# A denser MLP schedule inside the edge loop of layer 0 of a two-layer graph network

## The chip, the cores and the metric

The kernel runs on one core of one Trainium2 chip. The metric is the device time of one execution in microseconds (us); lower is better. The kernel before takes 2063.71 us, the median of three runs (2061.44 to 2063.91). A TensorE clock of 1.0 in a table means the full 2.4 GHz, 0.5 means 1.2 GHz.

## What is computed

Two layers work on 3125 nodes with 256 features. Each layer adds a graph attention (GNN) and a linear attention block ("mix") to the nodes, and then a mixture-of-experts block. The change lies in layer 0, in the stage that computes these two lines together:

```
xn = _layernorm(x, axis=-1)
x = x + _L0_gnn_ref(xn, ...) + _L0_mix_ref(xn[None], ...)[0]
```

The GNN part has 50000 edges, sorted by their destination:

```
h = x @ Wv + bv;  q = h @ wq + bq;  k = h @ wk + bk
e = q[src] + k[dst];  c = jnp.where(e > 0, e, NEG_SLOPE * e)
ex = exp(c - segment_max(c, dst)[dst])
out = segment_sum(h[src] * (ex / segment_sum(ex, dst)[dst])[:, None], dst)
```

The mix part ends, for every row, with two layernorms around an MLP with an exact gelu:

```
x1 = layer_norm(t + x, ln1_g, ln1_b)
h = gelu(x1 @ W1.T + b1, approximate=False)
y = h @ W2.T + b2
return layer_norm(y + x1, ln2_g, ln2_b)
```

## The kernel before, in words

The stage is `score_mix_sum_layer0`. Its edge work is cut into 83 groups of 5 steps of 128 edges. One group needs five indirect gathers on POOL (source rows by index, line 1733), one set of five distance tiles and one of five weighted one-hot tiles on ACT (`distances`, L1744, and `weigh`, L1757), five summing matmuls on PE (`total`, L2269), and five additions on DVE (`add`, L1980 and L1982). Chunks of four groups share a softmax step: scores, segment maxima by scans on DVE, `exps` on ACT (L1836), `weight_cols` on PE (L2252), `weights` on DVE (up to L1952).

All engines run the same written-out order of 89 slots, s = 0 to 88. In slot s PE sums group s - 6, and ACT weighs group s - 5. The node-tile work of the mix block (25 tiles of 128 rows) is woven in by half slots: u = 2s and u = 2s + 1. The order inside one slot, in words:

- PE: `total` 0, `mix_a(2s)`, `total` 1, `mix_b(2s)`, `total` 2, `mix_a(2s+1)`, `total` 3, `weight_cols` if a chunk ended in slot s - 1, `mix_b(2s+1)`, `total` 4, destination keys of group s + 1.
- ACT: `weigh(s-5)`, `mix(2s)`, `distances(s-4)`, `exps` if a chunk ended in slot s - 1, `mix(2s+1)`. Chunks end in slots 3, 7, ... 75, 78, 80 and 82, so `exps` stands in slots 4, 8, ... 76, 79, 81 and 83.
- DVE: the five `add` of group s - 6 with `mix_a` and `mix_b` of both halves and the pieces of the softmax between them.
- POOL: gather (g, j) waits until sum j of group g - 10 is done (`gathered` has ten lanes).

Two waits fasten the engines to each other in every slot. `weigh(g)` waits for `ph["sums_psum"] >= 5*(g-1)`, as the weighted one-hots have two buffers; in slot s + 1 that is the end of `total` 4 of slot s. `total` needs the one-hots of its group, which ACT made one slot earlier.

The MLP stream of tile t is laid out by two lists: `begins[t]`, the half slot in which DVE makes x1 (`scale_x1` L2077, `shift_x1` L2086), and `finals[t]`, in which DVE applies the second layernorm (`final_a` L2106, `final_b` L2113). Counted from `begins[t]`, before the change: PE transposes x1 into `ps` bank 2 at +2 (L2378, `row_transposes`), ACT copies it out at +2 (`copy_row_T`, L1776), PE multiplies by W1 at +4 (`up`, L2337, bank 0), ACT applies gelu at +6 (`gelu`, L1810), PE multiplies by W2 at +8 (`down`, L2350, bank 3), DVE adds at +9 (`add_y`, L2094), DVE takes the moments at +10, and for every fifth tile ACT takes a square root at +12 (L1829). Counted from `finals[t]`: PE transposes the finished row into the same bank 2 at +2, ACT copies it at +2 (also L1776), and PE multiplies by the router's weights at +4 (`old_logits`, L2368).

Waits of this stream that matter: `up(t)` waits for `hidden >= t`, that is for gelu(t - 1), as bank 0 is single. `row_transposes` waits until the tiles transposed before it have been copied out of bank 2; in `mix_a(u)` the x1 tile stands first and the finished row second. `down(t)` waits for gelu(t) and for `add_y(t-1)`.

The list before puts tiles at steps of 2, 3, 2, 3 half slots:

```
begins = [MLP + 5 * t // 2 for t in range(NODE_TILES)]
finals = [begins[five[-1]] + 14 + (2 * j if five[-1] == NODE_TILES - 1 else 5 * j // 2)
          for five in fives for j in range(RING)]
```

With MLP = 78 this gives begins 78, 80, 83, 85, 88, 90, ... 138 and finals 102, 104, 107, 109, 112, 114, ... 149, 152, ... 160.

Of the kernel before, what the change touches and what calls it, by code (L numbers as in the profile page):

```python
# [28 lines left out]
NODE_TILES = -(-NODES // P)  # L29
# [1546 lines left out]
def score_mix_sum_layer0(nc, S, A):  # L1576
# [13 lines left out]
    PROJECT, QUERY, MLP = -EARLY, 21, 78  # L1590
    with Phase(nc, "score_mix_sum") as ph:
# [48 lines left out]
        def tile(u, begin, every=1):  # L1640
            t = (u - begin) // every
            return t if (u - begin) % every == 0 and 0 <= t < NODE_TILES else None

        def parts(c):
# [1 line left out]
            n = min(sizes[c], LANES - h)  # L1646
            return [(g, h, n), (g + n, 0, sizes[c] - n)][:1 if n == sizes[c] else 2]

        begins = [MLP + 5 * t // 2 for t in range(NODE_TILES)]
        fives = [range(k, k + RING) for k in range(0, NODE_TILES, RING)]  # L1650
        finals = [begins[five[-1]] + 14 + (2 * j if five[-1] == NODE_TILES - 1 else 5 * j // 2)
                  for five in fives for j in range(RING)]

        def row_of(u, later, starts=begins):
            return starts.index(u - later) if u - later in starts else None
# [81 lines left out]
        def _(act):  # L1737
# [24 lines left out]
            def copy_T(t, name, used):  # L1762
                if t is None:
                    return
                act.wait_ge(ph[name + "_psum"], t + 1)
                if t >= 2:
                    act.wait_ge(ph[used], t - 1)
                a.activation(xT[:, t % 2, :, :], halves(ps[:, 2, 0:D]), ACT.Copy).then_inc(ph[name + "_ready"], 1)

            def copy_row_T(t, half, name, used):  # L1770
                if t is None:
                    return
                act.wait_ge(ph[name + "_psum"], t + 1)
                if t:
                    act.wait_ge(ph[used], t)
                a.activation(xT[:, half, :, :], halves(ps[:, 2, 0:D]), ACT.Copy).then_inc(ph[name + "_ready"], 1)  # L1776

            def kv_features(t):
                if t is None:
                    return  # L1780
                act.wait_ge(ph["kv_psum"], t + 1)
                if t >= 2:
                    act.wait_ge(ph["k_feature"], t - 1)
                    act.wait_ge(ph["kv_used"], t - 1)
                a.activation(neg[:, t % 2, :], ps[:, t % 2, 0:D], ACT.Relu, scale=-1.0).then_inc(ph["k_neg"], 1)
                a.activation(vf[:, t % 2, :, 0:P], halves(ps[:, t % 2, D:2 * D]), ACT.Copy).then_inc(ph["v_feature"], 1)
                act.wait_ge(ph["k_neg"], t + 1)
                a.activation(neg[:, t % 2, :], neg[:, t % 2, :], ACT.Exp, scale=-1.0).then_inc(ph["k_exp"], 1)
# [11 lines left out]
            def gelu(t):  # L1800
                if t is None:
                    return
                act.wait_ge(ph["h_psum"], t + 1)
                if t >= 2:
                    act.wait_ge(ph["y_psum"], t - 1)
                else:
                    act.wait_ge(ph["b1_shifted"], 1)
                    act.wait_ge(ph["q_feature"], NODE_TILES)
                for m in range(2):
                    ins = a.activation(hT[:, t % 2, m, :], ps[:, 0, m * P:(m + 1) * P], ACT.Gelu, bias=b1[:, m:m + 1])  # L1810
                ins.then_inc(ph["hidden"], 1)

            def mix(u):
                copy_T(tile(u, PROJECT), "fT", "kv_psum")
                kv_features(tile(u, PROJECT + 1))
                if u == QUERY:
                    act.wait_ge(ph["kv_used"], NODE_TILES)
                copy_T(tile(u, QUERY, 2), "qT", "q_psum")
                q_features(tile(u, QUERY + 1, 2))
                if u == MLP - 2:  # L1820
                    act.wait_ge(ph["eps_done"], 1)
                    a.activation(rstd[:, :], rstd[:, :], ACT.Sqrt).then_inc(ph["sqrt_done"], 1)
                copy_row_T(row_of(u, 2), 0, "xT", "h_psum")
                copy_row_T(row_of(u, 2, finals), 1, "oT", "old_psum")
                gelu(row_of(u, 6))
                k = five_of(u, 12)
                if k is not None:
                    act.wait_ge(ph["eps_done2"], k + 1)
                    a.activation(S.ln2_rstd[:, k * RING:(k + 1) * RING], S.ln2_rstd[:, k * RING:(k + 1) * RING], ACT.Sqrt  # L1829
                                 ).then_inc(ph["sqrt_done2"], 1)  # L1830
# [21 lines left out]
        def _(dve):  # L1852
# [236 lines left out]
            def add_y(t):  # L2089
                if t is None:  # L2090
                    return
                dve.wait_ge(ph["y_psum"], t + 1)
                own.wait()
                v.tensor_tensor(S.QF[:, t, :], ps[:, 3, 0:D], xr[:, t % 4, :], ALU.add).then_inc(ph["y_done"], 1)  # L2094
# [40 lines left out]
            def mix_b(u):  # L2135
                old_x(tile(u, PROJECT + 4))
                if u == QUERY - 1:
                    kv_blocks()
                attend(tile(u, QUERY + 4, 2))
                statistics(tile(u, QUERY + 5, 2))  # L2140
                moments(tile(u, QUERY + 6, 2), mv)
                shift_x1(row_of(u, 0))
                add_y(row_of(u, 9))
                moments(row_of(u, 10), S.ln2_mv)
                final_b(row_of(u, 0, finals))

# [78 lines left out]
        def _(pe):  # L2225
# [101 lines left out]
            def up(t):  # L2327
                if t is None:
                    return
                pe.wait_ge(ph["xT_ready"], t + 1)  # L2330
                if t:
                    pe.wait_ge(ph["hidden"], t)
                else:
                    pe.wait_ge(ph["q_feature"], NODE_TILES)
                for m in range(2):
                    for c in range(2):
                        ins = mm(ps[:, 0, m * P:(m + 1) * P], W1[:, c, m * P:(m + 1) * P], xT[:, 0, c, :],  # L2337
                                 start=c == 0, stop=c == 1)
                ins.then_inc(ph["h_psum"], 1)

            def down(t):
                if t is None:
                    return
                pe.wait_ge(ph["hidden"], t + 1)
                if t:
                    pe.wait_ge(ph["y_done"], t)
                else:
                    pe.wait_ge(ph["b1_shifted"], 1)
                for c in range(2):
                    ins = mm(ps[:, 3, 0:D], hT[:, t % 2, c, :], W2[:, c, :], start=c == 0, stop=c == 1)  # L2350
                ins.then_inc(ph["y_psum"], 1)
# [10 lines left out]
            def old_logits(t, s):  # L2362
                if t is None:
                    return
                pe.wait_ge(ph["oT_ready"], t + 1)
                pe.wait_ge(ph["k_summed"], sum(e <= s for e in ended))
                for c in range(2):
                    ins = mm(ps[:, 4, OLD + t * E0:OLD + (t + 1) * E0], xT[:, 1, c, :], Wr[:, c, :],  # L2368
                             start=c == 0, stop=c == 1)
                ins.then_inc(ph["old_psum"], 1)  # L2370
# [10 lines left out]
            def mix_a(u):  # L2381
                t = tile(u, PROJECT)
                if t is not None:
                    transposes(t, S.QF[:, t, :], "fT")
                t = tile(u, QUERY, 2)
                if t is not None:
                    if t == 0:
                        pe.wait_ge(ph["fT_ready"], NODE_TILES)
                    transposes(t, S.QF[:, t, :], "qT")
                if u == MLP + 3:  # L2390
                    b1_shift()
                n, n_old = rows_T_at(u)
                t = row_of(u, 2)
                if t is not None:
                    pe.wait_ge(ph["qT_ready"], NODE_TILES)
                    pe.wait_ge(ph["x1_ready"], t + 1)
                    row_transposes(xr[:, t % 4, :], "xT", n - 1, n_old)
                t = row_of(u, 2, finals)
                if t is not None:
                    pe.wait_ge(ph["old_ready"], t + 1)  # L2400
                    row_transposes(S.X[:, t, :], "oT", n, n_old)
                kv_sums(tile(u, PROJECT + 3))
                numerators(tile(u, QUERY + 3, 2))
                down(row_of(u, 8))

            def mix_b(u):
                project_kv(tile(u, PROJECT + 1))
                query(tile(u, QUERY + 1, 2))
                up(row_of(u, 4))
                old_logits(row_of(u, 4, finals), u // 2)  # L2410

            same = sum(n == CHUNK for n in sizes)
            mm(ps[:, 5, 0:same], S.ones[0:1, :], S.relX[0:1, 0:same * STEPS_C:STEPS_C], start=True, stop=True)
# [973 lines left out]
```

## Time and profile before

| | us |
|---|---|
| median of three runs | 2063.71 |
| profiled execution | 2061.85 |
| span of its trace | 2060.1 |
| slots 14 to 29, query stream (175.9 to 272.4, borders by DVE's first `add`) | 6.03 each |
| slots 41 to 50, MLP stream alone (338.9 to 408.9) | 7.00 each |
| slots 51 to 64, MLP stream and finished rows (408.9 to 511.6) | 7.34 each |
| slots 65 to 81 (511.6 to 617.7) | 6.24 each |
| slots 82 to 88 to the stage's end (617.7 to 646.7) | 29.0 in all |

In the other rows a slot's border is the start of its `weigh` on ACT. The stage is one of a row of stages; what it takes longer or shorter passes on to the end, since the next stage starts with all of the edge sums. Engine names: PE is TensorE's matmuls, PEld its weight loads, ACT ScalarE, DVE VectorE, POOL GpSimd.

### The profile page before, as it was taken

Reading aid. Unit: us, or ns where it says so; the run is one execution under the profiler, and the core shown is the slowest. Engines: PE = TensorE matmul, PEld = TensorE weight load, DVE = VectorE, ACT = ScalarE, POOL = GpSimd, SP = SyncE. Lnnn points to the kernel's source line nnn. Section 1 sums busy time; section 2 is a strip of 40 time slices with the busy share of each in tenths; the row PEclk is TensorE's granted clock in tenths of the full one; section 3 lists DMA queues with packets and bytes.
Section 4 is the critical chain, followed back from the end, with each engine's and each line's share of the span. In section 5 each row is a group of like instructions: output and inputs, shape, how many; then the busy total and the mean of one; then the engine's idle time right before and its main releaser. Section 6 shows DMA issues by size and latency. Waiting matters only on the chain. (4 is left out here: it accounts for less than half of the span.)

```text
span 2060.1 us, 37579 instructions
## 1 busy us (share of the span) xinstructions
PE 1734.5 (84%) x9590; PEld 1425.9 (69%) x9591; DVE 1289.5 (63%) x4819; ACT 1117.3 (54%) x3149; POOL 956.3 (46%) x1074
## 2 busy tenths in 40 slices
PE   4789887777788379999999586999999999877898
PEld 3456665656655269999999465777777777657898
DVE  7568887667777811111111397999999999975411
ACT  3366667778775223333333252676777777655543
POOL 1757777766653421111111455776777777400000
PEclk8899999889989689999999799999999999978999
DMA  5635555544430655555555433554555555300000
GB/s 159 164 95 143 135 131 134 130 108 122 120 99 10 218 192 182 179 179 179 180 183 172 108 110 106 129 150 120 129 131 133 131 128 133 81 9 6 14 21 25
DMA packets 143568, 251.16 MB, mean 122 GB/s; under 512 B 36577, under 2 KB 98574, under 8 KB 143278
## 3 DMA queue, kind: packets, MB, share of 16 engines
q0 software_dynamic: 44976, 123.30, 23.2%
q1 hardware_dynamic: 89258, 118.28, 18.5%
q10 hardware_dynamic: 9172, 7.75, 1.1%
q8 instruction: 62, 1.02, 0.2%
q14 instruction: 100, 0.82, 0.1%
HBM read 228.38 MB, written 20.85 MB: 121 GB/s over the span
## 5 line engine op out<-in xcount | busy, mean ns | idle before, releaser
L2624 POOL DMA_INDIRECT _and_layer_el_of_sources<-el_table,src_by_step x416 | 396.4, 953 | 163.8 <-issue 95.0
L1733 POOL DMA_INDIRECT xn_of_sources<-h_table,src_by_step x410 | 392.7, 958 | 163.8 <-issue 92.6
L2269 PE MATMUL ps<-xn_of_sources,_mix_sum_weighted_onehot 128*128 128x257 f32 x830 | 280.5, 436 | 22.2 <-DVE edge_sums L1982 17.9
L3187 PE MATMUL ps<-_and_layer_el_of_sources,ance_and_weighted_onehot 128*128 128x257 f32 x832 | 256.9, 394 | 34.4 <-DVE xn_then_edge_sums L2983 31.4
L1067 ACT ACTIVATE experts_hidden_T<-ps,experts_g_b_b 128x128 f32<-128x128 f32 x448 | 128.0, 369 | 269.9 <-PE ps L1110 269.9
L3152 PE MATMUL ps<-combine_and_layer_er,e_and_layer_dst_onehot_T 128*128 x832 | 255.4, 391 | 20.5 <-DMA _and_layer_el_of_sources<-el_table,src_by_step 13.1
L1982 DVE TENSOR_TENSOR edge_sums<-edge_sums,ps 128x257 f32 x393 | 162.5, 413 | 104.3 <-PE ps L2269 79.7
L1110 PEld LDWEIGHTS ps<-experts_xe_T,experts_expert_w 128*128 128x128 f32 x1792 | 210.2, 193 | 7.1 <-DVE experts_xe_T L1033 3.0
L1110 PE MATMUL ps<-experts_xe_T,experts_expert_w 128*128 128x128 f32 x1792 | 210.8, 276 | 3.7 <-DVE experts_xe_T L1033 3.7
L1121 PE MATMUL ps<-expert_w,experts_hidden_T 128*128 x896 | 202.8, 379 | 0.8 <-DVE experts_y_rows L1041 0.8
L3187 PEld LDWEIGHTS ps<-_and_layer_el_of_sources,ance_and_weighted_onehot 128*128 128x128 f32 x832 | 150.2, 192 | 72.2 <-DVE xn_then_edge_sums L2983 45.8
L3152 PEld LDWEIGHTS ps<-combine_and_layer_er,e_and_layer_dst_onehot_T 128*128 128x128 f32 x832 | 156.1, 193 | 59.7 <-issue 38.9
L1757 ACT ACTIVATE _mix_sum_weighted_onehot<-score_mix_sum_distance,weight_by_step,ore_mix_sum_minus_weight 128x128 f32<-128x128 f32 x382 | 155.7, 482 | 74.3 <-DVE weight_by_step L1952 37.0
L2269 PEld LDWEIGHTS ps<-xn_of_sources,_mix_sum_weighted_onehot 128*128 128x128 f32 x830 | 144.1, 208 | 66.7 <-DVE edge_sums L1982 46.9
L2983 DVE TENSOR_TENSOR xn_then_edge_sums<-xn_then_edge_sums,ps 128x257 f32 x394 | 164.0, 416 | 36.9 <-DVE and_layer_shifted_scores L2952 14.1
L1121 PEld LDWEIGHTS ps<-expert_w,experts_hidden_T 128*128 128x128 f32 x896 | 165.9, 190 | 21.4 <-issue 1.2
L2673 ACT ACTIVATE ance_and_weighted_onehot<-ance_and_weighted_onehot,d_layer_weights_of_chunk,e_and_layer_minus_weight 128x128 f32<-128x128 f32 x416 | 170.0, 480 | 17.9 <-issue 11.5
L2652 ACT ACTIVATE ps<-ps 128x512 f32<-128x512 f32 x208 | 120.2, 579 | 106.0 <-DVE ps L2871 95.0
L2879 DVE CUSTOM_DVE_ANT_0 ps<-ps,bine_and_layer_attn_rows 128x256 f32<-128x256 f32 x416 | 166.1, 440 | 0.6 <-ACT ps L2652 0.6
L1033 DVE TENSOR_SCALAR experts_xe_T<-ps,experts_g_b_b 128x128 f32<-128x128 f32 x112 | 40.8, 406 | 199.0 <-PE ps L1101 183.6
L1015 POOL COPY experts_node_idx<-node_of_slot 128x1 int32 x56 | 10.2, 182 | 286.1 <-PE ps L1101 284.2
L2660 ACT ACTIVATE ance_and_weighted_onehot<-iota_row,rel_by_step 128x128 f32<-128x128 f32 x416 | 131.5, 389 | 0.2
(472 smaller groups left out, 3166.5 us busy)
## 6 DMA issues: line engine op xcount, KB each, us to landing
experts_expert_w<-in_eW SPq DMA_DIRECT2D x56, 1024.0 KB, 5.0
bine_and_layer_rel_bcast<-rel_by_step_rows SPq DMA_DIRECT2D x104, 128.0 KB, 3.1
score_mix_sum_rel_bcast<-rel_by_step_rows SPq DMA_DIRECT2D x83, 160.0 KB, 3.1
expert_w<-in_eW SPq DMA_DIRECT2D x8, 1024.0 KB, 10.6
y_by_slot<-experts_y_rows ACTq DMA_DIRECT2D x56, 128.0 KB, 1.7
_and_layer_el_of_sources<-el_table,src_by_step POOLq DMA_INDIRECT x416, 2.9
xn_of_sources<-h_table,src_by_step POOLq DMA_INDIRECT x415, 2.9
h_table<-xn_and_x SPq DMA_DIRECT2D x5, 642.5 KB, 3.9
```

The source lines that it names most:

```text
L1110: ins = nc.tensor.matmul(S.ps[:, 2 + 2 * h + m // 4, (m % 4) * P:(m % 4 + 1) * P], W1[:, h, c, m * P:(m + 1) * P], xT[:, h, c, :], start=c ...
L1121: ins = nc.tensor.matmul(S.ps[:, 1, 0:D], hT[:, h, m, :], S.W2[:, bass.ds(e, 1), m, :].squeeze(1), start=m == 0, stop=m == HC - 1)
L1733: nc.gpsimd.indirect_dma_start(got[:, g % LANES, j, :], None, S.htab_dram, bass.IndirectOffsetOnAxis(ap=S.srcX[:, g * GROUP + j:g * GROUP ...
L1757: ins = a.activation(hotw[:, g % 2, j, :], far[:, g % 2, j, :], ACT.Relu, scale=minus[:, chunk_of[g] % 2, k:k + 1], bias=S.weightX[:, g * ...
L1982: ins = v.tensor_tensor(sums, sums, new, ALU.add)
L2269: mm(ps[:, sums_bank(m), 0:D + 1], hotw[:, g % 2, j, :], got[:, g % LANES, j, :], start=True, stop=True).then_inc(ph["sums_psum"], 1)
L2624: nc.gpsimd.indirect_dma_start(got[:, g % LANES, j, :], None, S.eltab_dram, bass.IndirectOffsetOnAxis(ap=S.srcX[:, g * FOUR + j:g * FOUR + ...
L2673: ins = a.activation(hotw[:, g % 2, j, :], far[:, j, :], ACT.Relu, scale=minus[:, chunk_of[g] % 2, k:k + 1], bias=weight_ring[:, chunk_of[ ...
L2879: ins = v.tensor_tensor_reduce(out=z_of(g, j), in0=z_of(g, j), in1=attn[:, :], scale=1.0, scalar=0.0, op0=ALU.mult, op1=ALU.add, accum_out ...
L2983: ins = v.tensor_tensor(sums, sums, new, ALU.add)
L3152: ins = mm(z_of(g, j), hot[:, g % 2, j * P:(j + 1) * P], er[:, bass.ds(blocks_of[g][j], 1), :].squeeze(1), start=True, stop=not by_pe)
L3187: mm(ps[:, sums_bank(m), 0:D + 1], hotw[:, g % 2, j, :], got[:, g % LANES, j, :], start=True, stop=True).then_inc(ph["sums_psum"], 1)
```

## The change

The step between tiles becomes two half slots throughout: begins 78, 80, 82, ... 126, and finals 100, 102, ... 148. The steps of a tile stand closer together: `up` at +3 for +4, gelu at +5 for +6, `down` at +6 for +8, `add_y` at +7 for +9, and `old_logits` at +3 for +4 after `finals`. In `mix(u)` on ACT gelu moves ahead of the two copies. The moments (+10), the square root (+12) and its neighbours keep their distances.

```diff
-        begins = [MLP + 5 * t // 2 for t in range(NODE_TILES)]
+        begins = [MLP + 2 * t for t in range(NODE_TILES)]
         fives = [range(k, k + RING) for k in range(0, NODE_TILES, RING)]
-        finals = [begins[five[-1]] + 14 + (2 * j if five[-1] == NODE_TILES - 1 else 5 * j // 2)
+        finals = [begins[five[-1]] + 14 + 2 * j
                   for five in fives for j in range(RING)]
...
+                gelu(row_of(u, 5))
                 copy_row_T(row_of(u, 2), 0, "xT", "h_psum")
                 copy_row_T(row_of(u, 2, finals), 1, "oT", "old_psum")
-                gelu(row_of(u, 6))
...
-                add_y(row_of(u, 9))
+                add_y(row_of(u, 7))
...
-                down(row_of(u, 8))
+                down(row_of(u, 6))
...
-                up(row_of(u, 4))
-                old_logits(row_of(u, 4, finals), u // 2)
+                up(row_of(u, 3))
+                old_logits(row_of(u, 3, finals), u // 2)
```

## Rows read from the trace of the kernel before

**Rows 1.** The page: span, busy time by engine, and the group of the gathers.

```profile
span 2060.1 us, 37579 instructions
...
PE 1734.5 (84%) x9590; PEld 1425.9 (69%) x9591; DVE 1289.5 (63%) x4819; ACT 1117.3 (54%) x3149; POOL 956.3 (46%) x1074
...
L1733 POOL DMA_INDIRECT xn_of_sources<-h_table,src_by_step x410 | 392.7, 958 | 163.8 <-issue 92.6
```

**Rows 2.** Busy time by stretch: slots 14-29, 41-50, 51-64, 65-81, 82-88.

```profile
core 0: us, PE busy (x) PEld busy (x) DVE busy (x) ACT busy (x) POOL busy (x), PEclk, DMA share, GB/s
175.90:272.40 96.50, 84.74 (x482) 63.07 (x482) 85.79 (x337) 62.03 (x181) 73.05 (x77) 0.98 0.54 139
338.90:408.90 70.00, 52.92 (x270) 41.60 (x268) 44.57 (x155) 51.80 (x134) 52.93 (x57) 0.85 0.51 130
408.90:511.60 102.70, 78.58 (x446) 61.93 (x447) 74.90 (x257) 77.45 (x202) 68.43 (x72) 0.89 0.43 116
511.60:617.70 106.10, 84.69 (x434) 62.81 (x432) 79.21 (x284) 77.99 (x214) 68.11 (x71) 0.90 0.42 110
617.70:646.70 29.00, 25.07 (x81) 13.83 (x81) 19.67 (x64) 19.80 (x56) 0.00 (x0) 0.88 0.00 1
```

**Rows 3.** Waits of POOL, 176 to 300 us: us, times, longest.

```profile
POOL xn_of_sources L1733 <- issue: 23.8, 78, 0.3
POOL xn_of_sources L1733 <- PE ps L2269: 6.4, 21, 0.3
```

**Rows 4.** Waits, 338.9 to 511.6 us: who waited for whom, us, times, longest.

```profile
POOL xn_of_sources L1733 <- PE ps L2269: 24.2, 38, 4.8
PE ps L2337 <- ACT score_mix_sum_neg_part L1810: 23.4, 13, 3.4
ACT _mix_sum_weighted_onehot L1757 <- DVE weight_by_step L1952: 11.7, 3, 4.8
```

**Rows 5.** Timeline of ACT, slot 54 and the next slot's start.

```profile
428.15 2.03 ACT L1757 ACTIVATE _mix_sum_weighted_onehot<-score_mix_sum_distance,weight_by_step,ore_mix_sum_minus_weight 128x128 f32<-128x128 f32 x5
430.09 1.55 ACT L1744 ACTIVATE score_mix_sum_distance<-iota_row,rel_by_step 128x128 f32<-128x128 f32 x5
431.55 0.36 ACT L1776 ACTIVATE score_mix_sum_row_T<-ps 128x256 f32<-128x256 f32 x1
431.81 0.60 ACT L1810 ACTIVATE score_mix_sum_neg_part<-ps,score_mix_sum_b 128x128 f32<-128x128 f32 x2
434.25 0.49 ACT L1757 ACTIVATE _mix_sum_weighted_onehot<-score_mix_sum_distance,weight_by_step,ore_mix_sum_minus_weight 128x128 f32<-128x128 f32 x1 [1.83 <-PE ps L2269]
```

**Rows 6.** Timeline of PE at the end of slot 54 (clock 1.0).

```profile
432.56 1.13 PE L2337 MATMUL ps<-score_mix_sum_row_T,score_mix_sum_w_qkv 128*128 128x128 f32 x8 [1.04 <-ACT score_mix_sum_neg_part L1810]
433.52 0.60 PE L2269 MATMUL ps<-xn_of_sources,_mix_sum_weighted_onehot 128*128 128x257 f32 x2
```

**Rows 7.** Timeline of ACT, slot 44, in which a chunk's exps stands.

```profile
356.30 2.03 ACT L1757 ACTIVATE _mix_sum_weighted_onehot<-score_mix_sum_distance,weight_by_step,ore_mix_sum_minus_weight 128x128 f32<-128x128 f32 x5
359.81 1.28 ACT L1836 ACT_TABLE_LOAD   x1
361.80 0.31 ACT L1836 ACTIVATE score_mix_sum_powers<-e_mix_sum_shifted_scores 20x129 f32<-20x129 f32 x1 [0.70 <-DVEq L1941]
362.12 1.28 ACT L1810 ACT_TABLE_LOAD   x1
363.42 0.63 ACT L1810 ACTIVATE score_mix_sum_neg_part<-ps,score_mix_sum_b 128x128 f32<-128x128 f32 x2
368.05 1.26 ACT L1757 ACTIVATE _mix_sum_weighted_onehot<-score_mix_sum_distance,weight_by_step,ore_mix_sum_minus_weight 128x128 f32<-128x128 f32 x3 [4.00 <-DVE weight_by_step L1952]
```

**Rows 8.** Timeline of PE at the end of slot 44.

```profile
364.19 2.04 PE L2337 MATMUL ps<-score_mix_sum_row_T,score_mix_sum_w_qkv 128*128 128x128 f32 x8 [1.59 <-ACT score_mix_sum_neg_part L1810]
366.03 1.07 PE L2269 MATMUL ps<-xn_of_sources,_mix_sum_weighted_onehot 128*128 128x257 f32 x2
```

**Rows 9.** Timeline of ACT, slot 60: first and last row of its span.

```profile
473.86 2.03 ACT L1757 ACTIVATE _mix_sum_weighted_onehot<-score_mix_sum_distance,weight_by_step,ore_mix_sum_minus_weight 128x128 f32<-128x128 f32 x5 [1.83 <-PE ps L2269]
482.25 0.88 ACT L1757 ACTIVATE _mix_sum_weighted_onehot<-score_mix_sum_distance,weight_by_step,ore_mix_sum_minus_weight 128x128 f32<-128x128 f32 x2 [0.36 <-issue]
```

**Rows 10.** Timeline, slot 53: a copy on ACT, and the transposes that waited.

```profile
424.02 0.36 ACT L1776 ACTIVATE score_mix_sum_row_T<-ps 128x256 f32<-128x256 f32 x1
424.52 0.41 PE L2378 MATMUL ps<-ident,score_mix_sum_x_ring 128*128 128x128 f32 x2 [0.95 <-ACT score_mix_sum_row_T L1776]
```

**Rows 11.** Timeline of PE, slot 55: router logits, then a sum.

```profile
438.44 0.51 PE L2368 MATMUL ps<-score_mix_sum_w_router,score_mix_sum_row_T 128*128 128x8 f32 x4
438.81 0.68 PE L2269 MATMUL ps<-xn_of_sources,_mix_sum_weighted_onehot 128*128 128x257 f32 x2
```

**Rows 12.** Timeline of ACT, slots 84 and 85, without node-tile work.

```profile
628.98 2.03 ACT L1757 ACTIVATE _mix_sum_weighted_onehot<-score_mix_sum_distance,weight_by_step,ore_mix_sum_minus_weight 128x128 f32<-128x128 f32 x5 [1.24 <-PE ps L2269]
632.51 2.03 ACT L1757 ACTIVATE _mix_sum_weighted_onehot<-score_mix_sum_distance,weight_by_step,ore_mix_sum_minus_weight 128x128 f32<-128x128 f32 x5
```

## The prediction

> **What bounds the kernel now.** I read the page first for the whole [rows 1]: no engine is busy throughout, PE leads with 84%. That is a mean over stages, so I went to busy time by stretch [rows 2]. The change touches only slots 39 to 82 of one stage. There POOL sets a floor: in the query stretch 16 slots take 96.5 us, 6.03 each, while POOL works back to back: a gather takes 958 ns [rows 1], and each of its pauses there is at most 0.3 us, whoever ends it [rows 3]. In slots 41 to 50 a slot takes 70.0 / 10 = 7.00 us, in 51 to 64 it takes 102.7 / 14 = 7.34 us, both above that floor, and in 65 to 81 it takes 106.1 / 17 = 6.24 us. No engine fills those 7.0 to 7.3 us (PE 77%, ACT 75%, DVE 73%, POOL 67% in slots 51 to 64), so a chain of short steps is the limit, not a load. The waits of that stretch name it [rows 4]: POOL stands idle 24.2 us behind PE's sums; PE waits 23.4 us, 13 times, for gelu before `up`; and ACT waits 11.7 us in three pieces for the weights of a chunk.
>
> The timelines show why. In slot 54 [rows 5, 6] `up` and the gelu that it waits for stand in the same odd half slot. The slot then is one serial chain: `weigh` starts at 428.15, the distances 1.94 us later, a copy 1.46 us after that, gelu 0.26 us later and lasting 0.60, then 0.15 us to the start of `up` on PE at 432.56, 0.96 to `total` 4, and 0.73 to the next `weigh`, which waited for just that sum. Sum: 1.94 + 1.46 + 0.26 + 0.60 + 0.15 + 0.96 + 0.73 = 6.10 us, with both engines taking turns. In slot 44 [rows 7, 8] the same chain also holds the chunk's `exps` and two table loads of 1.28 us, PE runs at the lower clock afterwards, and `weigh` waits another 4.00 us: 368.05 - 356.30 = 11.75 us. Slot 60 [rows 9] has the same exps, but its `up` comes a half slot later than the gelu, in slot 61: 482.25 - 473.86 = 8.39 us. So an `up` chained to a gelu in the same late half slot costs 3.4 us where a chunk's exps stands.
>
> **The change part by part.** First, where the chain falls. Before, a tile's `up` stands at begins + 4 and the previous tile's gelu at begins(previous) + 6. With steps of 2 and 3 the pair shares an odd half slot once in ten half slots (slots 44, 49, 54, 59, 64, 69), shares an even one once, where gelu runs before the distances, and lies apart in the other two cases. After, `up(t)` is at begins + 3 and gelu(t - 1) at begins(t) - 2 + 5, the same half slot, and as all begins are even it is odd in every case. So all of slots 41 to 64 are of the kind of slot 54. That is the step on which all hangs.
>
> Second, gelu ahead of the copies costs and gives nothing: gelu always falls in odd half slots and the copies (begins + 2, finals + 2) in even ones, so the two never meet.
>
> Third, bank 2. Before, the x1 transposes and those of a finished row never share a half slot. After, both stand in `mix_a` of one even half slot in slots 51 to 64. PE must wait until ACT has copied the x1 tile, and ACT copies only after `weigh`. Slot 53 shows the hop [rows 10]: transposes that waited for a copy begin 0.50 us after it begins. The chain of a slot with finished rows becomes: 1.94 to the first copy, 0.50 to the transposes, 0.38 for them and 0.18 back to ACT (the hop between gelu and `up` is 0.15), 0.26 for the second copy, 1.46 distances, 0.60 gelu, 0.15, 0.96 `up`, 0.37 router logits, which now stand between `up` and `total` 4 [rows 11], 0.73 to the next `weigh`: 7.53 us. That no such pair of transposes is in the trace of before leaves this term a bound: between 0.4 (all hidden) and 1.9 us (PE at the lower clock) over 6.10; I take 1.4, from the row of slot 53.
>
> Fourth, the sum over slots 41 to 50 (no finished rows). Ordinary slots 42, 43, 45, 46, 47, 50 at 6.2: 37.2. Slot 41 with gelu's first table load: 6.1 + 1.3 = 7.4. Chunk slots 44 and 48 at 11.75: 23.5. Slot 49 with the square root, whose two loads and 0.2 us of work stand ahead of gelu: 6.1 + 2.8 = 8.9. Together 77.0 against 70.0: +7.0 us. Were PE at full clock in the chunk slots, they would be shorter by (2.04 - 1.13) + (1.07 - 0.60) = 1.4 us each [rows 6, 8].
>
> Slots 51 to 64: eight ordinary ones at 7.5 are 60.0. Chunk slots 52, 56, 60 at 11.75 + 1.4 - 0.7 = 12.45, since exps in slot 44 already waited 0.70 us for DVE and the longer start fills that: 37.4. Slots 54 and 59 with the square root at 7.5 + 2.8: 20.6. Slot 64 has both: 12.45 + 1.5 = 14.0. Together 132.0 against 102.7: +29.3 us. Slot 65 so starts 36.3 us late, at 511.6 + 36.3 = 547.9.
>
> Fifth, what comes back. Slots 65 to 75 hold finished rows only and 76 to 81 nothing of the mix block, where before x1 tiles run until slot 73 and finished rows until slot 82. POOL is pinned by its lanes: at the start of slot 65 it may have issued group 68, so 14 groups remain, at 6.03 us 84 us, and the last chunk's scores in slot 82 need them. A bare slot costs 3.53 us [rows 12], one with exps more. Before, 65 to 81 took 106.1 for 17 slots at 6.24. I take 92: above POOL's 84, and near 5.4 a slot, the middle between a bare slot and slots with two tile streams, with four to five chunk slots near 8.4 [rows 9] and the rest near 4. That gives back 14.1 us. The ends 86 and 100 stay open. Slots 82 to 88 stay at 29.0, as nothing of the MLP stood there but one pair of router matmuls.
>
> Nothing else moves: but for a few table loads the instructions and DMAs are the same in number; the DMA triggers on SP and the gathers on POOL keep their order. DVE's work of a tile now bunches in even halves, about 2.5 us between its first and third additions, and hides behind PE's wait for the copy; without that cover it would be late for the chunk's scans by under 1 us in six slots, 5 us in all.
>
> Sum: + 7.0 + 29.3 - 14.1 = +22.2 us. Against the profiled execution, 2061.85 (span 2060.1), that is 2084.1; the median of the runs lies 1.9 us above that execution, and I forecast 2085.
>
> **A rule beside the trace.** In slot 44 a table load of 1.28 us is followed by its activation 1.30 us after the load's start [rows 7]. The Trainium skill, "ScalarE: Activation LUTs", section "What ACT_TABLE_LOAD costs", counts 1283 ns for the load and some 1380 ns more for a drain, about 2.66 us for each switch. By that figure the two loads of a chained chunk slot would cost an estimated 5.3 us rather than 2.6, and the rise would be larger by some tens of us; here the first part agrees with the row and the second does not show, so the sum goes without it.
>
> **The rivals.** (a) Faster. The stretch keeps its pace and the tail is shed: if slots 41 to 64 took their present mean of 7.2 us, the 14 us of the fifth step would come back whole, 2064 - 14 = 2050. For it speaks POOL's idle time of 24.2 us in that stretch [rows 4], which only a shorter MLP stream can return. Against it stands that every slot now has the chain. It decides at (172.7 + 14.1) / 24 = 7.8 us for the mean slot of 41 to 64: below that the kernel is faster, and my sum has 8.7.
>
> (b) No change: the bank 2 hop is mostly hidden (0.4 for 1.4 us, -14) and the chunk slots run at full clock (-8.4 over six); then +22.2 - 14 - 8.4 = 0, at 2064.
>
> (c) Slower still. PE now stands idle about 2 us for a copy and 1 us for gelu in each slot. The granted clock is 0.85 and 0.89 over the two stretches, so 20 to 30% of them at 1.2 GHz [rows 2]. At that level `up` and the sum behind it are 1.4 us longer [rows 6, 8], and all of it is on the chain now. Were half of the 18 other slots at the lower level, 9 x 1.4 = 13 us more, at 2098. The Trainium skill's page "TensorE: Matmul & The Clock Gate", section "HAM oscillation — how this bites in real kernels", says that repeated idle gaps bring the lower clock back each time; it would favour this case.
>
> That the change doesn't do what it says can be ruled out for the density (only the first two tiles keep their begins); for gelu's new place it holds, as said.
>
> **How the numbers follow.** The forecast with its bounds, 2070 to 2095: 0.68. Rival (c) beyond 2095: 0.13. Rival (b), up to 2070: 0.10. Rival (a): 0.09. About 0.2% (4 us) is what a measurement of this kernel can tell from no change. Within it, 2059.6 to 2067.8, I put 0.07; slower 0.84, with the part of (b) between 2068 and 2070; faster 0.09. The range reaches to parts of (b) and (c): 2066 to 2100.
>
> **What would show it.** In the profile after: PE waiting for gelu before `up` in nearly every one of slots 41 to 64, 25 us or more together, and `weigh` waiting for the sum behind it; a new wait of PE's transposes of `x` for the copy L1776, about 14 times 1 to 2 us; slots 41 to 50 near 7.7 us and 51 to 64 near 9.4; slots 65 to 81 near 5.4; POOL's wait for PE's sums grown by some 35 us before slot 65. The forecast is wrong if ordinary slots of 51 to 64 take under 7 us, or if `weigh` doesn't wait for the sum after a chained `up`.

## The result, and the profile after

The changed kernel takes 2099.53 us (median of four runs, 2099.10 to 2099.82) against 2063.0; the ratio on record is 1.0168, 95% interval 1.0142 to 1.0194 (the quotient of the two medians, 1.0177, lies inside it). It is slower by 36.5 us, on the side that was forecast, but 14.5 us above the forecast of 2085. It lies inside the range by only 0.5 us, and beyond 2095, in the part that the prediction had given to rival (c).

The page of the kernel after: span, busy time by engine, and the group of POOL's gathers.

```profile
span 2098.0 us, 37576 instructions
...
PE 1760.6 (84%) x9590; PEld 1443.8 (69%) x9591; DVE 1292.6 (62%) x4819; ACT 1115.5 (53%) x3148; POOL 958.1 (46%) x1074
...
L1733 POOL DMA_INDIRECT xn_of_sources<-h_table,src_by_step x410 | 393.6, 960 | 208.8 <-PE ps L2269 115.4
```

The work is the same: ACT and POOL are busy within 2 us of before. PE is busy 26.1 us longer with the same 9590 matmuls, as its mean granted clock fell from 0.933 to 0.924. POOL's idle time before a gather grew from 163.8 to 208.8 us [rows 1]. Busy time by stretch, for slots 41 to 50, 51 to 64, 65 to 81 and 82 to the stage's end; the columns are those of [rows 2]:

```profile
342.00:420.10 78.10, 56.47 (x294) 44.41 (x292) 46.31 (x155) 52.91 (x140) 52.63 (x55) 0.86 0.43 115
420.10:563.60 143.50, 102.82 (x509) 82.69 (x509) 85.14 (x286) 84.26 (x216) 67.92 (x72) 0.78 0.32 83
563.60:657.10 93.50, 76.65 (x346) 53.36 (x344) 71.12 (x255) 68.53 (x192) 67.74 (x71) 0.84 0.49 124
657.10:686.60 29.50, 25.21 (x77) 13.44 (x77) 19.51 (x63) 19.80 (x56) 0.00 (x0) 0.88 0.00 1
```

| | before | after | measured | forecast |
|---|---|---|---|---|
| up to slot 41 | 338.9 | 342.0 | +3.1 | 0 |
| slots 41 to 50 | 70.0 | 78.1 | +8.1 | +7.0 |
| slots 51 to 64 | 102.7 | 143.5 | +40.8 | +29.3 |
| slots 65 to 81 | 106.1 | 93.5 | -12.6 | -14.1 |
| slot 82 to the stage's end | 29.0 | 29.5 | +0.5 | 0 |

The sum is +39.9 us, and the later stages take 2.0 us less: +37.9 in the span. Most of the 3.1 us ahead of slot 41 (some 2 us) comes from slots that the change doesn't touch; slot 40, into which the first `up` moved, took 9.28 us for 8.11.

The waits of 342.0 to 563.6 us (who waited for whom, total, times, longest):

```profile
POOL xn_of_sources L1733 <- PE ps L2269: 75.8, 43, 4.8
ACT _mix_sum_weighted_onehot L1757 <- PE ps L2269: 46.7, 18, 4.0
PE ps L2337 <- ACT score_mix_sum_neg_part L1810: 30.1, 19, 4.4
ACT _mix_sum_weighted_onehot L1757 <- DVE weight_by_step L1952: 25.8, 6, 4.9
PE ps L2378 <- issue: 20.3, 13, 1.7
```

`up` waits for gelu in 19 of the 24 slots, where it waited 13 times before; all six chunk slots now end in a wait of `weigh` for the weights, where three did [rows 4]; and the waits of the transposes L2378 are new. The profile puts 13 of these down to "issue" and one more, of 1.6 us, to the copy by name; in slot 51 below the transposes start 0.50 us after the copy. POOL's wait for PE's sums grew from 24.2 to 75.8 us, by 51.6 us where some 35 were forecast: POOL follows, it doesn't lead.

The timeline of ACT in slot 43 of the kernel after is the chain of [rows 5], now in a slot that had no such chain before:

```profile
356.97 2.03 ACT L1757 ACTIVATE _mix_sum_weighted_onehot<-score_mix_sum_distance,weight_by_step,ore_mix_sum_minus_weight 128x128 f32<-128x128 f32 x5 [1.83 <-PE ps L2269]
358.91 0.36 ACT L1776 ACTIVATE score_mix_sum_row_T<-ps 128x256 f32<-128x256 f32 x1
359.17 1.56 ACT L1744 ACTIVATE score_mix_sum_distance<-iota_row,rel_by_step 128x128 f32<-128x128 f32 x5
360.63 0.60 ACT L1810 ACTIVATE score_mix_sum_neg_part<-ps,score_mix_sum_b 128x128 f32<-128x128 f32 x2
363.06 0.49 ACT L1757 ACTIVATE _mix_sum_weighted_onehot<-score_mix_sum_distance,weight_by_step,ore_mix_sum_minus_weight 128x128 f32<-128x128 f32 x1 [1.83 <-PE ps L2269]
```

363.06 - 356.97 = 6.09 us, against 6.10 in the forecast's sum. Slots 42, 43, 45, 46, 47 and 50 all take 6.09 or 6.10. In slot 51, the first with both streams, ACT shows the second part:

```profile
420.12 2.03 ACT L1757 ACTIVATE _mix_sum_weighted_onehot<-score_mix_sum_distance,weight_by_step,ore_mix_sum_minus_weight 128x128 f32<-128x128 f32 x5 [1.83 <-PE ps L2269]
422.06 0.36 ACT L1776 ACTIVATE score_mix_sum_row_T<-ps 128x256 f32<-128x256 f32 x1
423.01 0.38 ACT L1776 ACTIVATE score_mix_sum_row_T<-ps 128x256 f32<-128x256 f32 x1 [0.59 <-PE ps L2378]
423.29 1.56 ACT L1744 ACTIVATE score_mix_sum_distance<-iota_row,rel_by_step 128x128 f32<-128x128 f32 x5
424.75 0.60 ACT L1810 ACTIVATE score_mix_sum_neg_part<-ps,score_mix_sum_b 128x128 f32<-128x128 f32 x2
427.63 0.49 ACT L1757 ACTIVATE _mix_sum_weighted_onehot<-score_mix_sum_distance,weight_by_step,ore_mix_sum_minus_weight 128x128 f32<-128x128 f32 x1 [2.28 <-PE ps L2269]
```

and PE in the same slot:

```profile
422.56 0.41 PE L2378 MATMUL ps<-ident,x 128*128 128x128 f32 x2 [1.65 <-ACT score_mix_sum_row_T L1776]
...
425.50 1.13 PE L2337 MATMUL ps<-score_mix_sum_row_T,score_mix_sum_w_qkv 128*128 128x128 f32 x8 [0.25 <-ACT score_mix_sum_neg_part L1810]
426.47 0.51 PE L2368 MATMUL ps<-score_mix_sum_w_router,score_mix_sum_row_T 128*128 128x8 f32 x4
426.83 0.68 PE L2269 MATMUL ps<-xn_of_sources,_mix_sum_weighted_onehot 128*128 128x257 f32 x2
```

The transposes of the finished row start 0.50 us after the copy, after a wait of 1.65 us; the second copy follows 0.45 us behind them; `up`, router logits and the sum close the slot at 7.51 us, against 7.53 in the sum. What the sum lacked is, for the greater part, the clock. Slot 55 begins at 1.2 GHz:

```profile
463.48 0.66 PE L2378 MATMUL ps<-ident,x 128*128 128x128 f32 x2 [0.91 <-issue]
463.93 1.92 PE L2350 MATMUL ps<-score_mix_sum_w_qkv,score_mix_sum_neg_part 128*128 128x256 f32 x4
```

and the slot takes 8.35 us: `down` takes 1.92 us for the 1.03 of slot 51. Busy time and granted clock (the third number from the end, PEclk) of the ordinary slots 53, 57, 58 and 63:

```profile
440.73:448.91 8.18, 6.44 (x35) 5.30 (x34) 4.30 (x13) 4.64 (x14) 3.40 (x4) 0.69 0.22 62
482.53:491.97 9.44, 7.70 (x35) 6.25 (x34) 4.38 (x12) 4.64 (x14) 4.15 (x5) 0.59 0.23 63
491.97:499.43 7.46, 5.45 (x36) 4.41 (x37) 4.99 (x14) 4.64 (x14) 4.31 (x6) 1.00 0.44 107
541.51:548.98 7.47, 5.57 (x37) 4.43 (x38) 6.42 (x24) 4.64 (x14) 4.80 (x5) 1.00 0.40 111
```

The eight ordinary slots fall into two kinds. Slots 51, 58, 62 and 63 have a granted clock of 1.00 and take 7.46 to 7.51 us. Slots 53, 55, 57 and 61 have 0.59 to 0.69 and take 8.18 to 9.44 us, with the same work on ACT and PE; each follows a slot with a chunk's exps or a square root, in which PE had stood idle and run at 1.2 GHz. In these four `up` doesn't wait for gelu at all: the copy releases the transposes, and PE then works through `down`, the sums and `up` without a pause that ACT could end. In slots 54 and 59 it is `up`, the router logits and the sum behind them that are slow: 2.05, 0.86 and 1.21 us for 1.13, 0.51 and 0.68.

### The profile page after: what moved, and what is told of

Read it like the earlier page. It is cut to its first block and busy times, and to the rows that moved or that the text cites. A ratio compares the mean times of both kernels' runs of the same rounds, so it can differ in the third digit from the quotient of the medians.

```text
span 2098.0 us, 37576 instructions
## 1 busy us (share of the span) xinstructions
PE 1760.6 (84%) x9590; PEld 1443.8 (69%) x9591; DVE 1292.6 (62%) x4819; ACT 1115.5 (53%) x3148; POOL 958.1 (46%) x1074
## 5 line engine op out<-in xcount | busy, mean ns | idle before, releaser
L1733 POOL DMA_INDIRECT xn_of_sources<-h_table,src_by_step x410 | 393.6, 960 | 208.8 <-PE ps L2269 115.4
L2269 PE MATMUL ps<-xn_of_sources,_mix_sum_weighted_onehot 128*128 128x257 f32 x830 | 286.1, 451 | 22.9 <-DVE edge_sums L1982 18.8
L2269 PEld LDWEIGHTS ps<-xn_of_sources,_mix_sum_weighted_onehot 128*128 128x128 f32 x830 | 152.3, 215 | 71.8 <-DVE edge_sums L1982 46.2
L2983 DVE TENSOR_TENSOR xn_then_edge_sums<-xn_then_edge_sums,ps 128x257 f32 x394 | 163.0, 414 | 37.8 <-DVE and_layer_shifted_scores L2952 14.1
L2673 ACT ACTIVATE ance_and_weighted_onehot<-ance_and_weighted_onehot,d_layer_weights_of_chunk,e_and_layer_minus_weight 128x128 f32<-128x128 f32 x416 | 170.1, 481 | 18.8 <-issue 11.5
L1033 DVE TENSOR_SCALAR experts_xe_T<-ps,experts_g_b_b 128x128 f32<-128x128 f32 x112 | 40.8, 405 | 199.7 <-PE ps L1101 184.6
L1015 POOL COPY experts_node_idx<-node_of_slot 128x1 int32 x56 | 10.2, 181 | 285.6 <-PE ps L1101 283.8
## 6 DMA issues: line engine op xcount, KB each, us to landing
expert_w<-in_eW SPq DMA_DIRECT2D x8, 1024.0 KB, 10.7
```

The source lines that it names most:

```text
L1733: nc.gpsimd.indirect_dma_start(got[:, g % LANES, j, :], None, S.htab_dram, bass.IndirectOffsetOnAxis(ap=S.srcX[:, g * GROUP + j:g * GROUP ...
L2269: mm(ps[:, sums_bank(m), 0:D + 1], hotw[:, g % 2, j, :], got[:, g % LANES, j, :], start=True, stop=True).then_inc(ph["sums_psum"], 1)
L2673: ins = a.activation(hotw[:, g % 2, j, :], far[:, j, :], ACT.Relu, scale=minus[:, chunk_of[g] % 2, k:k + 1], bias=weight_ring[:, chunk_of[ ...
L2983: ins = v.tensor_tensor(sums, sums, new, ALU.add)
```

## The experiments

Each is a whole kernel. The stretches are from the start of `weigh` to the start of `weigh`, read from the timeline of ACT; "slot 41" is where the stretch starts.

| kernel | median us | ratio to before (95%) | slot 41 | 41 to 50 | 51 to 64 | 65 to 81 |
|---|---|---|---|---|---|---|
| before | 2063.0 | | 338.9 | 70.0 | 102.7 | 106.1 |
| after | 2099.5 | 1.0168 (1.0142 to 1.0194) | 342.0 | 78.1 | 143.5 | 93.5 |
| e1_steps_alone | 2081.2 | 1.0073 (1.0056 to 1.0090) | 342.6 | 70.6 | 111.8 | 109.6 |
| e2_finals_odd | 2071.9 | 1.0029 (1.0018 to 1.0041) | 342.5 | 77.7 | 116.2 | 91.1 |
| e3_gelu_at_4 | 2085.6 | 1.0087 (1.0070 to 1.0104) | 337.1 | 64.1 | 141.5 | 95.4 |
| e4_gelu4_finals_odd | 2046.5 | 0.9901 (0.9870 to 0.9932) | 340.6 | 66.4 | 100.9 | 91.8 |
| e6_gelu4_behind | 2068.8 | 1.0027 (1.0001 to 1.0054) | 339.8 | 64.8 | 126.9 | 94.0 |
| e7_gelu4_behind_odd | 2042.7 | 0.9912 (0.9878 to 0.9946) | 338.9 | 66.0 | 100.9 | 91.0 |
| e8_filler | 2093.7 | 1.0164 (1.0128 to 1.0200) | 335.6 | 78.7 | 140.1 | 94.6 |
| e9_spare_acts_after | 2111.3 | 1.0244 (1.0209 to 1.0280) | 337.7 | 83.1 | 149.2 | 93.8 |
| e10_spare_acts_e4 | 2053.6 | 0.9937 (0.9917 to 0.9957) | 340.9 | 69.6 | 108.4 | 92.9 |
| e11_steps_down7 | 2067.3 | 1.0008 (0.9989 to 1.0027) | 335.0 | 69.8 | 103.1 | 108.8 |
| e12_two_chains_cut | 2044.6 | 0.9898 (0.9879 to 0.9918) | 340.6 | 64.3 | 99.7 | 91.8 |

The kernel before ran beside each set; its medians there were 2066.12 (e1 to e4), 2064.03 (e6 to e9) and 2065.14 (e10 to e12), and the ratios with their intervals are those on record, which are not exactly the quotients of the medians.

Two things limit what one number says. The start of slot 41 lies anywhere from 335.0 to 342.6 us, though only slots 39 and 40 ahead of it can hold a moved step. And e7 and e12 are the same program, yet their stretches differ by 1.7, 1.2 and 0.8 us.

**Two chains, cut one at a time.** The theory is that the late gelu (first chain) and the shared bank 2 (second chain) make the time. The rival is that two streams at full density are simply too much work for a slot. e2 moves the finished rows off the x1 tiles' half slots:

```diff
-        finals = [begins[five[-1]] + 14 + 2 * j
+        finals = [begins[five[-1]] + 15 + 2 * j
```

> The changed kernel with finals one half slot later (15 for 14), so that a finished row's transposes never share a half slot with an x1 tile's. Chain theory with the bank 2 hop as its second part: ordinary slots of 51 to 64 fall from 7.5 to 6.1 us, the slots with a table load by about the same 1.4 us, and what the low clock adds goes too: 2099.5 - 14 x 1.4 - 5 to 10 = 2070 to 2080. Rival, the work of two streams itself fills the slot: the rows are only moved, 2095 to 2100.

It took 2071.9, as the theory had it. Busy time in slots 51 to 64:

```profile
420.10:536.30 116.20, 88.91 (x505) 71.97 (x505) 82.70 (x286) 82.86 (x217) 68.57 (x72) 0.88 0.40 103
```

The stretch is 27.3 us shorter, its granted clock is 0.88 for 0.78, and seven of the eight ordinary slots take 6.09 or 6.10 us. Nearly all of the gain lies there; slots 41 to 50 take 77.7 for 78.1.

e3 takes away the first chain instead:

```diff
-                gelu(row_of(u, 5))
+                gelu(row_of(u, 4))
```

> The changed kernel with gelu one half slot earlier (+4 for +5), in the even half ahead of the distances and of exps; up stays odd. Chain theory: slots 42 to 50 lose the gelu chain and fall to POOL's floor near 6.1 us, chunk slots there from 11.3 to near 8.6, about -11 us; slots 51 to 64 keep the chain through bank 2 (copy, transposes, down, sums, up), 7.2 to 7.8 us for ordinary ones, chunk slots 10 for 13, about -20 us; 2065 to 2075. Rival, the clock or the load sets the slots: within 5 us of 2099.5.

Slots 41 to 50 fell by 14.0 us to 64.1, more than expected. But 51 to 64 stayed at 141.5, and the whole at 2085.6 lies 10 us above the 2065 to 2075 that was expected. The timeline of ACT in slot 62 shows why:

```profile
512.42 2.03 ACT L1757 ACTIVATE _mix_sum_weighted_onehot<-score_mix_sum_distance,weight_by_step,ore_mix_sum_minus_weight 128x128 f32<-128x128 f32 x5 [4.09 <-PE ps L2269]
514.36 0.60 ACT L1810 ACTIVATE score_mix_sum_neg_part<-ps,score_mix_sum_b 128x128 f32<-128x128 f32 x2
514.86 0.37 ACT L1776 ACTIVATE score_mix_sum_row_T<-ps 128x256 f32<-128x256 f32 x1
515.77 0.38 ACT L1776 ACTIVATE score_mix_sum_row_T<-ps 128x256 f32<-128x256 f32 x1 [0.55 <-PE ps L2378]
```

Here gelu does stand ahead of the copies, in one half slot with them, and it delays the copy on which the transposes, `down`, the sums and `up` wait. The slot takes 7.38 us at full clock and 9.0 to 9.2 where PE is at the lower one in slots 51, 58 and 63; slots 53, 55, 57 and 61 take 10.2 to 11.2. e6 puts gelu behind the copies:

```diff
-                gelu(row_of(u, 5))
                 copy_row_T(row_of(u, 2), 0, "xT", "h_psum")
                 copy_row_T(row_of(u, 2, finals), 1, "oT", "old_psum")
+                gelu(row_of(u, 4))
```

> The changed kernel with gelu at +4 as in e3_gelu_at_4, but behind the two copies. Theory of the second chain (weigh, copy, transposes of the finished row, down, sums, up): with gelu no longer between weigh and the copy, that chain is shorter by 0.5 us in slots 51 to 64 and by another 1.3 us where gelu loads its table: 2085.6 - 7 - 8 = near 2070, with ordinary slots of 51 to 64 at 7.2 to 8.2 us. Rival, e3 was held by the gelu work itself: within 4 us of 2085.6.

2068.8 with 51 to 64 at 126.9, 14.6 us less, and ordinary slots from 6.87 us. Its runs spread more than the others' (2059.7 to 2082.2), and the profiled one (2075.3) was slow among them, so the size is known to a few us only; the sign is clear.

e4 makes both edits (gelu at +4 ahead of the copies, finals 15):

> Both edits at once. Chain theory: neither chain is left; ordinary slots of 41 to 64 at 6.0 to 6.4 us, chunk slots near 8.8, so slot 65 starts near 510 us, and with slots 65 to 81 at 5.5 us each as in the changed kernel the whole is 2045 to 2055, faster than both kernels. Rival, POOL's lanes or the load of two streams: no faster than the kernel before, 2063 or more.

2046.5: faster than both kernels, as the theory of two chains had it, with the same work and the same density as the changed kernel. That rules out the rival. e7 is e4 with gelu behind the copies:

> The same order with finals one half slot later, as in e4_gelu4_finals_odd (2046.5). Theory of two chains: neither is there, so the order of copy and gelu is worth nothing: within 5 us of 2046.5. Rival, the order of copy and gelu matters by itself: 5 to 15 us away.

2042.7, within the 5 us. With both chains cut the order of gelu and copies makes no difference that can be told: e4's runs spread from 2039 to 2052. Busy time in slots 41 to 50 and 51 to 64 of e7:

```profile
338.90:404.90 66.00, 52.26 (x294) 40.99 (x292) 45.81 (x155) 52.89 (x140) 50.16 (x53) 0.94 0.50 130
404.90:505.80 100.90, 85.89 (x504) 69.72 (x505) 82.11 (x286) 81.02 (x216) 71.71 (x75) 0.93 0.45 122
```

PE is busy 85% of the second stretch, ACT 80%, at a clock of 0.93: the density that took 143.5 us takes 100.9. e12 is e7 once more:

> e7_gelu4_behind_odd once more, with more rounds, as the best version: 2043 within 4 us, ratio 0.988 to 0.993 to the kernel before.

2044.6, ratio 0.9898 (0.9879 to 0.9918), as expected. Its gain over the kernel before lies in slots 41 to 50 (64.3 for 70.0), 51 to 64 (99.7 for 102.7) and above all in 65 to 81 (91.8 for 106.1).

**The gelu ahead of the copies, in the changed kernel.** There gelu falls in odd half slots and the copies in even ones, so putting it back behind them would give every engine the same order of instructions. No run bears on this step.

**A dose of ACT time.** e9 puts two spare activations into a scratch tile ahead of each gelu of the changed kernel:

```diff
+                for m in range(2):
+                    a.activation(spare[:, t % 2, m, :], S.iota_row[:, :], ACT.Abs)
                 for m in range(2):
                     ins = a.activation(hT[:, t % 2, m, :], ps[:, 0, m * P:(m + 1) * P], ACT.Gelu, bias=b1[:, m:m + 1])
```

> The changed kernel with two spare activations of 128 columns (0.31 us apart) ahead of each gelu. Chain theory: ACT's row and PE's up run in series in each of slots 41 to 64, so all of it shows: 24 x 0.62 = 15 us, 2112 to 2117, slot 42 at 6.7 us for 6.09. Rival, ACT has idle time in these slots (1.8 us and more before each weigh) that takes it up: under 5 us, up to 2104.

```profile
346.95 2.03 ACT L1758 ACTIVATE _mix_sum_weighted_onehot<-score_mix_sum_distance,weight_by_step,ore_mix_sum_minus_weight 128x128 f32<-128x128 f32 x5 [3.17 <-PE ps L2272]
...
350.61 0.50 ACT L1811 ACTIVATE score_mix_sum_spare<-iota_row 128x128 f32<-128x128 f32 x2
351.01 0.61 ACT L1813 ACTIVATE score_mix_sum_neg_part<-ps,score_mix_sum_b 128x128 f32<-128x128 f32 x2
353.44 0.49 ACT L1758 ACTIVATE _mix_sum_weighted_onehot<-score_mix_sum_distance,weight_by_step,ore_mix_sum_minus_weight 128x128 f32<-128x128 f32 x1 [1.83 <-PE ps L2272]
```

The timeline of ACT in slot 42: the spare pair delays gelu by 351.01 - 350.61 = 0.40 us, and the slot takes 6.49 for 6.09, all 0.40 of it. ACT stands idle 1.83 us in the very slot and none of that takes the dose up. 24 slots give 9.6 us; slots 41 to 64 together took 232.3 for 221.6 us, 10.7 more, and the median rose by 11.7, to just under the 2112 to 2117 that were expected; the 15 us came from a spacing of 0.31 us for one activation where it was 0.20. e10 gives the same dose to e4:

> e4_gelu4_finals_odd with the same two spare activations ahead of each gelu that added 11.7 us to the changed kernel (0.41 us in each of 24 slots). Chain theory: here up doesn't follow in the same late half, so PE's part no longer stands behind them; only slots in which ACT has no idle time left take them up, 2 to 8 us, 2048 to 2054. Rival, ACT's load bounds every slot: 11 us or more, 2058.

It rose by 7.0 us, to 2053.6, within what was expected. But by the profiles slots 41 to 64 rose by 10.7 us, exactly as in e9 (e10's profiled execution, at 2061.5, was its slowest), and its slots too show the 0.40 us in full: slot 42 takes 4.97 for 4.57, slot 54 6.35 for 5.95. ACT stands idle 0.3 to 0.8 us ahead of most of its `weigh` there. So the two doses do not tell a chained ACT from an unchained one. That the chains make the time is shown by cutting them (e2, e3, e4), not by the doses.

**The clock.** e8 fills PE's waits with spare transposes whose result is overwritten:

```diff
+            def filler(n, m):
+                pe.wait_ge(ph["added"], bank_used(m) + 1)
+                for _ in range(n):
+                    tr(ps[:, sums_bank(m), 384:512], S.ident[:, :], S.ident[:, :])
...
+                    if row_of(u, 2) is not None:
+                        filler(4, (u // 2 - SUM) * GROUP + 1)
                     row_transposes(S.X[:, t, :], "oT", n, n_old)
...
+                    if row_of(2 * s, 2) is not None:
+                        filler(8, (s - SUM) * GROUP + 4)
                     weight_cols(ended.index(s - 1))
```

> The changed kernel with spare transposes on PE where it waits: four ahead of the finished row's transposes in slots 51 to 64, eight ahead of the chunk's weight columns in slots 44 to 64. They do no useful work and write only where the next sum will overwrite. Clock theory (PE's waits drop the granted clock from 0.89 to 0.78 in slots 51 to 64, and up and the sum on the chain then run at 1.2 GHz): the clock rises to 0.9 or more and the stretch falls from 143.5 towards the 132 us that the sum gave, 2085 to 2092. Rival, the clock costs nothing that ends late: 2099 or, with the spare work on the path, up to 2110.

```profile
414.30:554.40 140.10, 108.12 (x597) 88.15 (x597) 85.08 (x287) 84.30 (x217) 68.87 (x73) 0.84 0.32 86
```

The granted clock of slots 51 to 64 rose from 0.78 to 0.84 and the stretch fell by 3.4 us, in spite of more work on PE. What the clock does shows slot by slot. In chunk slots 52 and 56 `up` took 1.13 us for 2.05, and slots 52, 56 and 60 took 12.12, 12.12 and 12.31 us for 13.10, 13.10 and 14.08. Slot 55 now begins at full clock (its four spare transposes take 0.60 us) and takes 7.45 for 8.35. In chunk slots 44 and 48 the eight spare transposes were not enough: `up` stayed at 2.05 and 2.04 us, and the slots took 11.35 and 11.48 us for 11.15 and 11.47. Slots 53, 57 and 61 still begin at 1.2 GHz (the same four take 1.06): with the spare work in their way they take 9.39, 9.38 and 9.22 us, for 8.18, 9.44 and 8.37.

The median of 2093.7 lies outside the 2085 to 2092 that were expected, and the kernel as a whole is not shown to be faster: its ratio to the kernel before, 1.0164, can't be told from the 1.0168 of the changed kernel, and of the 7.9 us between the two profiled executions 6.4 lie ahead of slot 41, where at most slot 40 has spare work (8.83 us for 9.28). So the clock is part of the missing 11.5 us of slots 51 to 64. What a clock of 0.9 would return stays open, as the fillers did not bring it there.

**The steps alone.** e1 is the kernel before with the closer steps and the old density:

> The kernel before with the closer steps alone (up +3, gelu +5 ahead of the copies, down +6, add_y +7, router logits +3), tiles still every two and a half half slots. Chain theory: an up still stands two half slots ahead of its own gelu, so the same share of tiles (one in four) has up and the previous gelu in one odd half slot; 2063 us within 6, slots 41 to 64 near 7.2 us. Rival: the closer steps themselves cost the time (a producer late for its consumer in every tile); then 2080 to 2100.

2081.2: the theory's 2063 was wrong. The waits of PE for `add_y` before `down`, in the kernel before (338.9 to 511.6 us):

```profile
PE ps L2350 <- DVE xn_and_x L2094: 3.4, 3, 3.0
```

and in e1 (342.6 to 524.9 us):

```profile
PE ps L2350 <- DVE xn_and_x L2094: 8.4, 5, 3.1
```

With `down` at +6 and tiles at steps of 2 and 3, for one tile in four `down(t)` and `add_y(t-1)` fall in the two halves of one slot (slots 45, 50, 55, 60 and two later ones). The longest of the waits, of 1.8, 2.0 and 3.1 us, stand in slots 50, 55 and 60. In slot 60 DVE has the chunk's scans ahead of that addition, PE waits 3.1 us, drops to 1.2 GHz, and the slot takes 13.8 us. e11 gives the pair half a slot more:

```diff
-                add_y(row_of(u, 7))
+                add_y(row_of(u, 8))
...
-                down(row_of(u, 6))
+                down(row_of(u, 7))
```

> e1_steps_alone (2081) with down at +7 and add_y at +8 in place of +6 and +7. Theory: e1 lost its 15 us because a tile's down came right behind the previous tile's add_y on DVE, which stands late in chunk slots (PE waited 8.4 us for it, 5 times); with half a slot more it is back within 5 us of the kernel before, 2063 to 2069. Rival: the closer up and gelu alone cost it, 2078 or more.

2067.3, ratio 1.0008 (0.9989 to 1.0027): no different from the kernel before. So the closer `up` and gelu cost nothing at the old density, and the close `down` does. In the changed kernel that wait doesn't arise, as all tiles there have `add_y(t-1)` in the slot before `down(t)`; its waits for 342 to 563.6 us name no wait of `down` for DVE.

The density alone, with the old steps and the old order, can't run by the waits in the code: with one buffer for the x1 tile, the copy of tile t + 1 at +2 waits for `up(t)` in the same half slot, `up(t)` waits for the gelu of tile t - 1, and that gelu stands behind the copy. The engines would wait for each other for ever. With gelu ahead of the copies that ring would be open; the density with the old steps and that order is untried, so what the closer steps by themselves do at the new density isn't shown.

## Why the prediction was right, and where it missed

- Where the chain falls (first step): right. Ordinary slots of 41 to 50 took 6.09 or 6.10. e3 and e6 show that it is the gelu's place that costs there.
- Slots 41 to 50 (the first part of the fourth step): 78.1 for 77.0, and the closeness is in part luck. Slots 41 and 49 took 8.87 and 10.07 for 7.4 and 8.9, as `up` in them took 2.05 and 1.73 us for 1.13; chunk slots 44 and 48 took 11.15 and 11.47 for 11.75, and the six ordinary ones 36.5 for 37.2.
- The move ahead of the copies does nothing (second step): right for the changed kernel. e3 and e6 show that it isn't harmless where gelu and copies meet.
- Bank 2 (third step): right, 7.46 to 7.51 us at full clock for 7.53; e2 takes it away again.
- Slots 51 to 64 (the second part of the fourth step): this is the term that was mis-sized, 132.0 for a measured 143.5. Every kind of slot was over: the eight ordinary ones 64.2 for 60.0, chunk slots 52, 56 and 60 together 40.3 for 37.4, slots 54 and 59 24.3 for 20.6, slot 64 14.7 for 14.0. The sum took ordinary slots and those with a square root at full clock, where the granted clock of the stretch fell from 0.89 to 0.78. The ordinary slots' whole excess lies in the four at 0.59 to 0.69. In slots 54 and 59 the slow `up`, router logits and sum account for 1.8 of 1.9 us each. Slot 60 begins at 1.2 GHz and takes 1.0 us more than 52 and 56; what else the chunk slots took beyond 12.45, which already holds a slow `up`, isn't taken apart.
- Rival (c) is thus what came, with a chance of 0.13 as a case of its own. Its price fits only in part. A slow `up` and sum on the chain is what slots 54 and 59 show. In the four slow ordinary slots `up` took 1.05 to 1.30 us, mostly at full clock and with no wait for gelu; there the transposes, `down` and the sums were slow. Rows 7 and 8 already show PE at the lower clock behind the wait for a table load, so it could have stood in the sum for slots 54 and 59 at least. e8 shows in slots 52, 55 and 56 that it comes back with the clock.
- The tail (fifth step): right in size, 93.5 for 92. Of its two workings the 5.4 us a slot fits (5.5 measured). The other, four to five chunk slots near 8.4 and the rest near 4, adds up to some 88 and not 92; measured are five chunk slots at 7.5 and twelve others at 4.7.
- DVE's scans and the other moved steps at nothing: right for the changed kernel, wrong for the same steps at another density (e1).
- Rivals (a) and (b) fell. The mean slot of 41 to 64 took 221.6 / 24 = 9.2 us, above the 7.8 below which (a) would begin. But (a)'s price was real: the tail gave back 12.6 us, and e12 keeps it.
- Table loads: in slot 48 of the kernel after a load starts at 398.05 and its gelu at 399.34, 1.29 us later; each of the chained chunk slots 44 and 48 has two loads and took 11.15 and 11.47 us. The drain that the Trainium skill adds in "ScalarE: Activation LUTs", section "What ACT_TABLE_LOAD costs", does not show there either.

## What to carry to other kernels

When several engines run one written order, look for the step that waits for another engine's step in the same position: placed late in the turn, it makes both engines' turns add up, and no engine looks full. Before a stream is made denser, write down for every pair (producer, consumer) which half slot each falls in; parity can turn a wait that hit one tile in four into one that hits all, and two streams that share a buffer should be put on different parities. Price the slots on such a chain, and those right behind them, at the lower TensorE clock where PE will have stood idle long: here ten of the fourteen slots 51 to 64 were under full clock, all that hold a table load for exps or a square root and the ordinary ones right behind four of those.

## What the runs showed of the hardware that was not expected

Spare matmuls in PE's waits can buy back time in the slots that they bring to full clock: with 88 more matmuls recorded in slots 51 to 64 (597 for 509), the granted clock rose from 0.78 to 0.84 and the stretch took 3.4 us less, though slots 53 and 61, which stayed at 1.2 GHz at their start, grew by 1.2 and 0.9 us. For the kernel as a whole no gain is shown. And two activations (Abs of a constant row) on a 128 x 128 tile, with no scale or bias read per partition, cost ACT 0.40 us in its row, 0.20 each, where the distance tiles next to them cost (360.63 - 359.17) / 5 = 0.29 each.
